# Pacing GpSimd's gathers by points that ScalarE counts in layers 0 and 3

**Trace summary.** How to read it: one execution, slowest core, us unless ns; L and a number is a source line. 1 busy time by engine, 2 the same in 40 slices (tenths; PEclk the granted TensorE clock), 3 DMA queues, 4 the chain that set the end, 5 groups by cost and what they waited for, 6 DMA issues and landing times. The chain is left out here.

```text
span 32001.0 us, 387027 instructions
## 1 busy us (share of the span) xinstructions
PE 26165.6 (82%) x121076; PEld 17837.8 (56%) x121076; DVE 19484.0 (61%) x30088; ACT 7288.9 (23%) x13627; POOL 10159.8 (32%) x8836
## 2 busy tenths in 40 slices
PE   2998998877779998777789988777799987777899
PEld 2775446555554446555544465555544464555677
DVE  5336886555558884555578865555588855555433
ACT  0332221122222220122222211222222211111222
POOL 0000000177750000577710001777500005878300
PEclk9999998988889997888899979888899988888999
DMA  2120001444420003444400014444300035555433
GB/s 88 39 41 16 15 15 51 112 106 106 103 70 15 15 14 101 107 107 105 105 25 15 15 47 113 105 105 106 72 16 16 15 98 117 124 120 128 89 75 73
DMA packets 760288, 2245.71 MB, mean 70 GB/s; under 512 B 218964, under 2 KB 428948, under 8 KB 622744
## 3 DMA queue, kind: packets, MB, share of 16 engines
q1 hardware_dynamic: 318112, 1200.30, 16.8%
q0 software_dynamic: 441408, 1037.60, 12.9%
HBM read 1859.89 MB, written 385.13 MB: 70 GB/s over the span
## 5 line engine op out<-in xcount | busy, mean ns | idle before, releaser
L1495 POOL DMA_INDIRECT e_got<-table,e_idx x8192 | 9776.2, 1193 | 2699.3 <-issue 2574.7
L823 PE MATMUL b_p_conv<-b_z,b_diag 96*96 96x512 f32 (+1 forms) x11616 | 5261.8, 593 | 39.0 <-DVE b_acc L942 22.5
L942 DVE SCALAR_TENSOR_TENSOR b_acc<-b_z,b_dwc,b_acc 96x512 f32<-96x512 f32 (+1 forms) x6864 | 5144.4, 749 | 243.1
L1517 DVE TENSOR_TENSOR e_got<-e_got,e_wt 128x3072 f32<-128x3072 f32 x512 | 1717.5, 3354 | 3658.4 <-DMA e_got<-table,e_idx 3403.7
L823 PEld LDWEIGHTS b_p_conv<-b_z,b_diag 96*96 96x96 f32 (+1 forms) x11616 | 1853.7, 166 | 2452.8 <-issue 2365.7
L785 POOL DMA_DIRECT2D planes<-b_out x132 | 67.8, 514 | 9914.7 <-DVE b_out L966 9914.7
L556 PE MATMUL a_p_o<-const,a_rs 128*96 128x128 f32 x4096 | 827.3, 366 | 2503.1 <-DVE a_rs L662 2503.1
L491 PE MATMUL a_p_qk<-a_wst,a_stack 125*128 125x192 f32 x12288 | 2717.5, 363 | 21.9 <-DVE a_we L299 10.1
L283 PE MATMUL d_p<-d_xs,d_ws 125*96 125x512 f32 x9216 | 2518.3, 419 | 87.2 <-issue 52.4
L881 ACT ACTIVATE b_ys<-b_p_in 128x304 f32<-128x304 f32 x2112 | 890.9, 422 | 6927.7 <-PE b_p_in L832 6927.7
L491 PEld LDWEIGHTS a_p_qk<-a_wst,a_stack 125*128 125x128 f32 x12288 | 2340.5, 217 | 68.1 <-ACT a_qh L600 40.8
(11 more groups left out here) (267 smaller groups left out, 39231.9 us busy)
## 6 DMA issues: line engine op xcount, KB each, us to landing
e_got<-table,e_idx POOLq DMA_INDIRECT x8192
a_stack<-in_xp SPq DMA_DIRECT2D x256, 387.0 KB
c_stack<-planes SPq DMA_DIRECT2D x256, 387.0 KB
d_stack<-planes SPq DMA_DIRECT2D x256, 387.0 KB
table<-i_acc SPq DMA_DIRECT2D x256, 384.0 KB, 2.3
b_x<-planes SPq DMA_DIRECT2D x132, 395.1 KB
b_xr<-planes POOLq DMA_DIRECT2D x132, 395.1 KB, 4.7
planes<-b_out POOLq DMA_DIRECT2D x132, 395.1 KB, 4.0
```

The source lines that it names most:

```text
L823: mm = pe.matmul(p_conv[i % 2][0:M[g], :], diag[0:M[g], base + k, 0:M[g]], z[1 - par][g][0:M[g], QROWS * q + dy:QROWS * (q + 1) + dy, dx:d ...
L942: ins = dve.scalar_tensor_tensor(out=a, in0=z[1 - par][g][0:M[g], QROWS * q + dy:QROWS * (q + 1) + dy, dx:dx + W], scalar=dwc[0:M[g], g, k ...
L1495: pool.indirect_dma_start(out=self.got[k % 4][:, t, j * REC:(j + 1) * REC], out_offset=None, in_=self.flat, in_offset=bass.IndirectOffsetO ...
L1517: dve.tensor_tensor(flat, flat, self.wt[i][:, 64 * q:64 * q + 64].unsqueeze(2).broadcast_to([128, 64, C]), ALU.mult).then_inc(self.halved, 1)
```

**Old kernel.**

| | before |
|---|---|
| time, median of 3 | 32,011.57 us (31,969.46 to 32,016.13) |
| profiled execution: its own time, span | 32,002.53 us, 32,001.0 us |
| TensorE busy, mean granted clock | 26,165.6 us (82%), 0.912 |
| VectorE busy | 19,484.0 us (61%) |
| ScalarE busy | 7,288.9 us (23%) |
| GpSimd busy | 10,159.8 us (32%) |
| gathers (L1495): busy, count, mean | 9,776.2 us, 8,192, 1,193 ns |
| VectorE idle before the first op of a blend (L1517) | 3,658.4 us, 3,403.7 of them until gathers landed |

**Computes.**

```python
integ = jnp.cumsum(jnp.cumsum(x, axis=-1), axis=-2)
...
v00 = imt[bb, y0, x0]
v01 = imt[bb, y0, x1]
v10 = imt[bb, y1, x0]
v11 = imt[bb, y1, x1]
out = v00 * (1 - wx) * (1 - wy) + v01 * wx * (1 - wy) + v10 * (1 - wx) * wy + v11 * wx * wy
...
return (A + D - Bt - Ct) / area

h = jnp.einsum('bchw,oc->bohw', x, w_in)
h = jax.lax.conv_general_dilated(h, w_dw, window_strides=(1, 1), padding='SAME', feature_group_count=2 * HID, ...)
x1, x2 = jnp.split(h, 2, axis=1)
h = jax.nn.gelu(x1, approximate=False) * x2
y = jnp.einsum('bchw,oc->bohw', h, w_out)
```

**Patch.** ScalarE raises a semaphore at points of its step: four in a step of layer 0 (one unit), eight in a strip of layer 3 (two units), two in each slot of even number, ahead of its wait for the convolution and behind its gelu. GpSimd waits for point t+1 of unit n, counted from the unit's number, before it begins the four gathers of group t of unit n. The wait for the buffer stays.

```diff
--- before.py
+++ after.py
@@ -573,6 +573,8 @@
                                        p_qk[half][:, 0:4 * C2], ACT.Copy).then_inc(qk_copied, 1)
                     if front:
                         copy_qk(0)
+                        if boxes:
+                            boxes.point(act)
                     if back:
                         act.wait_ge(o_ready, n)
                         act.wait_ge(c_ready, n - 1)
@@ -1430,6 +1438,8 @@
          aux0, aux1, x0, x1, s0, s1, idx0, idx1) = semaphores(env, "e", [
              "halved", "used", "v_ready", "y_ready", "res_ready", "stats_done", "turn", "cleared",
              "aux_loaded0", "aux_loaded1", "x_loaded0", "x_loaded1", "stored0", "stored1", "idx_loaded0", "idx_loaded1"])
+
+        self.pace, = semaphores(env, "e", ["pace"])
         self.aux_loaded, self.x_loaded, self.stored, self.idx_loaded = [aux0, aux1], [x0, x1], [s0, s1], [idx0, idx1]
         sems = semaphores(env, "e", [f"gathered{i}" for i in range(2 * self.NB)])
         self.gathered = [sems[2 * i:2 * i + 2] for i in range(self.NB)]
@@ -1490,11 +1500,16 @@
                     pool.wait_ge(self.used, n - self.NB + 1)
                     pool.sem_inc(self.turn_sem, 1)
                     for t in range(4):
+                        pool.wait_ge(self.pace, (self.b * 4 * self.env.S + v * 16 + (i * 8 + k)) * 4 + (t + 1))
+                        pool.sem_inc(self.turn_sem, 1)
                         for j in range(4):
                             at = (k * 4 + t) * 4 + j
                             pool.indirect_dma_start(out=self.got[k % 4][:, t, j * REC:(j + 1) * REC], out_offset=None, in_=self.flat,
                                                     in_offset=bass.IndirectOffsetOnAxis(ap=self.idx[i][:, at:at + 1], axis=0)
                                                     ).then_inc(self.gathered[k % 4][t // 2], 16)
+
+    def point(self, act):
+        act.sem_inc(self.pace, 1)
 
     def clear(self, dve):
         if self.b == 0:
```

**Effect.** Slower: a run takes 4.4% more time than it did.

| | before | changed |
|---|---|---|
| time, median of 8 | 31,985.49 us | 33,371.56 us |
| ratio, 95% interval | | 1.0435 (1.0423 to 1.0446) |
| profiled execution: span | 32,001.0 us | 33,393.5 us |
| gathers beside layer 0, three stages, first to last start | 3,037.1 / 3,030.8 / 3,034.3 us | 3,038.1 / 3,035.5 / 3,035.9 us |
| gathers beside layer 3, first to last start | 3,203.4 us | 4,607.3 us |

A forecast was written before the change was run, and what follows sets the result against it. GpSimd was taken to bound beside layer 0; beside layer 3, gathers and blends would wait in turn. 32,012 + 1,325 (layer 3) + 60 (layer 0) gave about 33,400 us, range 32,900 to 33,950.

The forecast's parts named there:

- Beside layer 0 the counts hardly bind: Beside layer 0: units are blended two steps later, so GpSimd keeps up to two units of lead; only early starts cost.
- The early start before a stage's first step is lost, 60 us in three stages.: Beside layer 0: gathers could no longer begin before a stage's first step, 20 us for each of three stages, 60 us.
- Beside layer 3 gathering had been far ahead.: Beside layer 3, before the change: 50 us for a strip of two units, with gathering far ahead.
- Beside layer 3 one group of four gets through while VectorE is held; the next three wait for gelus behind the blend; 7.8 and 9.9 us after the blends.: Beside layer 3: after each such wait, twelve gathers take 15 us; a strip takes 70.7 us instead of 50, 1,325 us more.
- A landing of 4 us twice.: Beside layer 3: the last gathers before each of a strip's two blends take an estimated 4 us to land.
- The clock and the stages without gathers stay.: Whole kernel: the clock and the stages without gathers do not change; no time added.
- The way to the other side, a cadence of 1.25 us everywhere by evenly spaced gathers.: Layer 0's three stages would gain about 1,400 us, time near 32,000 us; no own chance; faster by over 0.2% got 0.05.

**Why the prediction was right in its outcome, and where its steps missed.**

The main cause, shown: in layer 3 the gathers of a unit wait for points (counts of ScalarE) of the very strip that blends the unit, so GpSimd stands while VectorE is held, and gathers and blends take turns where they had run side by side. A strip grew from 50.1 to 72.0 us, 64 strips make 1,404 us, and the kernel grew by 1,386 us (ratio 1.0435, 1.0423 to 1.0446). With GpSimd's waits beside layer 3 taken out alone the kernel took 31,982.9 us, 1.0001 of before; with every wait in place and the count begun eight points (one strip) ahead, 31,981.5 us, 1.0002. With one and two points ahead it took 32,832.5 and 32,344.7 us.

- *Beside layer 0 the counts hardly bind*, because a unit is blended two steps after the step that releases it. Right. In 2,000 us in the middle of a stage GpSimd had 0.6 us of idle time that ended with a point, and the three stages grew from 3,037 / 3,031 / 3,034 to 3,038 / 3,036 / 3,036 us.
- *The early start before a stage's first step is lost, 60 us in three stages.* This step missed: there was no early start to lose. In the first stage the indices that the gathers need landed at 6,267.4 us and the first gather started 1.0 us later, 5 us after ScalarE's first copy of step 0 (6,263.3). In the changed kernel that first copy had ended at 6,266.0 us, the indices landed at 6,270.0 us and the first gather started 1.2 us later. In the other two stages it was 1.0 us before the change and 1.2 us after it. So the indices, and not the points, set the start in both kernels. The term is near 0: the three stages together grew by 7 us.
- *Beside layer 3 gathering had been far ahead.* A wrong reading, though the sum did not use it. Before the change 124 of 128 blends there waited for gathers to land (1,098 us in all), and the first gather of a unit followed the last one of the unit before it after the usual 0.3 us, but for the seam between the two images. GpSimd had no lead to lose; what it lost was working without a break.
- *Beside layer 3 one group of four gets through while VectorE is held; the next three wait for gelus behind the blend; 7.8 and 9.9 us after the blends.* Right for the first blend of a strip: four gathers pass beside it, and the next go out 8.7 us after it (mean of 56 strips). Wrong for the second blend: no group gets through there. Point 1 of the next strip stands behind ScalarE's split of the next input, which waits for a convolution that TensorE issues behind an inverse transform, and that waits for VectorE's residual behind the held blend. In one strip (28,826.5 to 28,896.4 us) TensorE stood 18.3 us for that residual and ScalarE idled 23.3 us before its split. So after the second blend point 1 comes at 7.5 us and four groups (20.3 us) must follow, 27.8 us, where the forecast had point 2 at 9.9 us and three groups (15 us), 24.9 us.
- *A landing of 4 us twice.* Too high in sum. Before the second blend of a strip it was 1.8 us; before the first it was 1.8 us in every second strip and 5.5 us in the others, 3.7 us on average: 5.5 us together, where the forecast had 8. This took back most of what the missed group cost, and a strip of the 56 took 71.8 us, where 70.7 were forecast.
- *The clock and the stages without gathers stay.* The stages did: without the four stretches of gathers the profiled execution is 19 us shorter than before. The clock did not quite: beside layer 3 TensorE's mean granted clock fell from 0.84 to 0.74 of full speed (its two levels are 2.4 and 1.2 GHz), and its work there took 2,360 us instead of 2,289. TensorE was busy 51% of that stretch, 71% before. What the slower clock adds to the waits of a strip was not measured by itself.
- *The way to the other side, a cadence of 1.25 us everywhere by evenly spaced gathers.* It did not occur. What lengthens a gather is VectorE at work beside it on tensors in SBUF. In either kernel every gather over 1.1 us ran beside a VectorE operation with two inputs in SBUF, most often the first operations of a blend (1,143 of 1,522 such gathers beside layer 0 before the change), else mostly the split of an input. Beside layer 0 that did not change (1,525 afterwards). Beside layer 3 it did: 612 such gathers before, 137 afterwards, and the 443 us that GpSimd saved were spent standing at points.

So 33,400 us against 33,372 us measured owes something to luck: 60 us too much for layer 0, 79 us too little for layer 3 (1,325 for 1,404), and 27 us too much in the time it started from (32,012 us, where the median of 8 runs is 31,985).

**What to carry to other kernels.**

A count that releases work should run ahead of its use by what the producer needs to make it. Here a unit is sixteen gathers, some 20 us; two points ahead were too few and eight were enough, and nothing between was tried. Look up, for each consumer, in which step it takes what the point releases; with a distance of two steps (layer 0) the same pacing was free, with a distance of none (layer 3) it cost 4.4%, and one strip of distance gave it all back. Where every engine works in order, ask also which points can still be counted while the consumer is held: a group that cannot get through adds its time to the turn (four gathers, 5 us). And pacing an engine that sets the time of its stage, as GpSimd did in all four stretches, gained nothing here, even with the points early enough: its gathers beside layer 0 took as long as before, and with one strip of distance so did those beside layer 3.

**What the runs showed of the hardware.**

- A wait of GpSimd that is already met, and the increment behind it, did not show: the gap between gathers is 0.30 us with four such waits to a unit as with none. The kernel with 1,536 waits beside layer 0 alone, nearly all of them already met, and with all 2,048 counts of ScalarE, ran at 1.0001 of before.
- A gather that starts while VectorE multiplies in SBUF is held until that operation ends. In the changed kernel 389 gathers began during the first operation of a blend (3.36 us); 386 of them ended 0.8 us after it, and the other three, which began in its first 0.04 us, took 0.95 us as free ones do. One that began at 28,865.22, 1.1 us into the operation, took 3.10 us. The Trainium skill, SBUF — State Buffer, section "SBUF: two separate sides", says that VectorE and GpSimd share a pair of ports as an exclusive lock for a whole instruction, also where a VectorE operation with two SBUF inputs meets a GpSimd operation that reads SBUF. By that rule the trace agrees. It agrees on the other side too: of 5,902 gathers that ran beside no such operation, 2,064 of them beside other work of VectorE (one input, or one of two in PSUM), none took over 1.1 us.
- Landing took 1.7 to 1.9 us after the end of the last gather's instruction, 2.6 to 2.9 us after its start, in the quiet strips of the changed kernel. In the strips in which the weights, the reciprocals and an image for the boxes are loaded at that time it took 5.5 us on average and up to 8.2 us, and up to 9.1 us with the count one point ahead. The Trainium skill, DMA: Bandwidth & Descriptors, section "Anatomy of one DMA — SWDGE (gpsimd) path", gives about 2.0 us of fixed time for one such DMA. The quiet strips come near that; the others show that it is no bound beside other traffic.
